# The experts' first layer in six blocks of whole weight rows

## The edit

The first layer of an expert is loaded as six blocks ("chunks") of 128 whole weight rows (12 KB for each partition, 1.57 MB) and the second layer as eight transfers of 1.18 MB (9 KB for each partition), 14 transfers in place of 16. The rounds run all six blocks of the first layer, into three banks of 512 columns, then the second layer; the column tile b holds the units from 1536 b on. ScalarE evicts three times 512 columns, transposes, bias and gelu follow by quarters. `hidden` now holds four quarters and `biased` two; `upper` lies where `xc` and `xT` lie.

```diff
+        at_h, at_att, at_x, at_elu = RING * slot, RING * slot + HEADS * D * 4, 13 * slot, 13 * slot + D * 4
+        chunk_at = (at_att, at_h, at_h + HID * 4, 5 * slot, 5 * slot + HID * 4, 5 * slot + 2 * HID * 4)
+        lower_at = (at_x, at_elu + 2 * D * 4, 0, slot, 2 * slot, 3 * slot, 4 * slot, at_elu + 5 * D * 4)
...
+            def room(i):
+
+                if i == 0:
+                    sp.wait_ge(alpha_used, HEADS)
+                elif i in (1, 2):
+                    sp.wait_ge(alpha_used, HEADS)
+                    sp.wait_ge(agg_done, 2 * HEADS)
+                elif i < CHUNKS:
+                    sp.wait_ge(used, 22 + i)
+                elif i == CHUNKS:
+                    sp.wait_ge(x_based, 1)
+                    sp.wait_ge(used, 2 * HEADS + 4)
+                elif i == CHUNKS + 1:
+                    sp.wait_ge(used, 2 * HEADS + 10)
+                elif i < LOADS - 1:
+                    sp.wait_ge(used, 28 + i - CHUNKS - 2)
+                else:
+                    sp.wait_ge(used, GNN_HALVES)
...
-                        sp.wait_ge(used, GNN_HALVES + ROUND_HALVES * (r - 1) + i + 1)
-                    sp.dma_start(half_unit(i)[:, :, :], view).then_inc(moe_in[i], 16)
+                        sp.wait_ge(used, used_after(r - 1) + i + 1)
+                    if i < CHUNKS:
+                        sp.dma_start(chunks[i][:, :], w1[e, i * P:(i + 1) * P, :]).then_inc(moe_in[i], 16)
+                    else:
+                        u, b = (i - CHUNKS) // 2, (i - CHUNKS) % 2
+                        at = b * WIDE + u * HB
+                        view = w2[e, at:at + HB, :].rearrange("(p k) c -> p k c", p=P)
+                        sp.dma_start(lowers[i - CHUNKS][:, :, :], view).then_inc(moe_in[i], 16)
...
-                def take_upper(q):
-                    act.wait_ge(used, used_in(r, UNITS.index(("up", q)) + 1))
-                    S.copy(upper[:, q % 2, :], ps[:, q % 2, 0:HB]).then_inc(upper_ready, 1)
+                def take_upper(s):
+                    act.wait_ge(up_done, 3 * r + s + 1)
+                    S.copy(upper[:, s * BANK:(s + 1) * BANK], ps[:, s, 0:BANK]).then_inc(upper_ready, 1)
...
+                for s in range(3):
+                    take_upper(s)
+                for q in range(QU):
                     gelu(q)
...
+                def up(k):
+
+                    pe.wait_ge(moe_in[k], 16 * (r + 1))
+                    for s in range(3):
+                        for b in range(2):
+                            at = b * WIDE + s * BANK
+                            last = T.matmul(ps[b * CAP:(b + 1) * CAP, s, 0:BANK], gathered[:, k, :],
+                                            chunks[k][:, at:at + BANK], start=(k == 0), stop=(k == KT - 1))
+                        if k == KT - 1 and s < 2:
+                            last.then_inc(up_done, 1)
+                    if k == KT - 1:
+                        last.then_inc(up_done, 1)
+                    else:
+                        last.then_inc(used, 1)
...
+                def turn_upper(q):
+
+                    pe.wait_ge(upper_ready, 3 * r + min(q + 1, 3))
+                    for k in range(3):
+                        last = T.transpose(ps[:, q, k * P:(k + 1) * P], upper[:, q * HB + k:(q + 1) * HB:3],
+                                           ident[:, :])
+                        if q == 0 and k == 0:
+                            last.then_inc(used, 1)
+                    last.then_inc(turned, 1)
...
+                for k in range(3, KT):
+                    up(k)
                 turn_upper(0)
-                down(0, (0,))
                 turn_upper(1)
...
                 gather(5)
-                down(2, (0,))
+                down(0)
+                turn_upper(2)
+                down(1)
                 turn_upper(3)
...
+                down(2)
                 down(3)
```

More of the change, by code:

```diff
@@ L33 @@
 SLOTS = 16
+MOE_BYTES = SLOTS * 3 * D * 4
 KEEP = 12
@@ L48 @@
 GNN_HALVES = 2 * 2 * HEADS
-ROUND_HALVES = 2 * 2 * QU
+WIDE = HID // 2
+BANK = 512
+CHUNKS = KT
+DOWN = 2 * QU
+LOADS = CHUNKS + DOWN
 EARLY = 3
@@ L52 @@
 WARM = (6, 4, 9, 13, 2, 9, 4, 6, 4, 4, 8, 20)
-SLOT_OF = (12, 9, 10, 11, 13, 5, 6, 7, 14, 8, 0, 1, 2, 3, 4, 15)
-UNITS = [("up", 0), ("up", 1), ("down", 0), ("up", 2), ("down", 1), ("up", 3), ("down", 2), ("down", 3)]
 def gnn_moe_kernel(nc, x, src, dst, gw1, gas1, gad1, gb1, gw2, gas2, gad2, gb2,
@@ L104, in gnn_moe_kernel @@
             [("eluT", [P, HEADS * KT, P])]])
-        slots = [nc.alloc_sbuf_tensor_at(f"slot{i}", [P, 3, D], f32, offset=first_slot + i * 3 * D * 4)
-                 for i in range(SLOTS)]
-        assert top[0] == first_slot + SLOTS * 3 * D * 4
+        slot = 3 * D * 4
+        slots = [nc.alloc_sbuf_tensor_at(f"slot{i}", [P, 3, D], f32, offset=first_slot + i * slot)
+                 for i in range(RING)]
+        at_h, at_att, at_x, at_elu = RING * slot, RING * slot + HEADS * D * 4, 13 * slot, 13 * slot + D * 4
+        chunk_at = (at_att, at_h, at_h + HID * 4, 5 * slot, 5 * slot + HID * 4, 5 * slot + 2 * HID * 4)
+        lower_at = (at_x, at_elu + 2 * D * 4, 0, slot, 2 * slot, 3 * slot, 4 * slot, at_elu + 5 * D * 4)
+        chunks = [nc.alloc_sbuf_tensor_at(f"chunk{i}", [P, HID], f32, offset=first_slot + at)
+                  for i, at in enumerate(chunk_at)]
+        lowers = [nc.alloc_sbuf_tensor_at(f"lower{i}", [P, 3, D], f32, offset=first_slot + at)
+                  for i, at in enumerate(lower_at)]
+        assert top[0] == first_slot + MOE_BYTES
         (rows, cf_w, cf_v, cf_t, cf_m, cf_mm, cf_s, cf_x, cf_n, cf_p, cf_b, cf_y, cf_th, cf_q, cf_r, cf_a,
@@ L124, in gnn_moe_kernel @@
         x1 = place("x1", [P, D])
-        xc = place("xc", [P, D])
+        xc, xT, upper = region([[("xc", [P, D]), ("xT", [P, KT, P])], [("upper", [P, WIDE])]])
         xn = place("xn", [P, D])
-        xT = place("xT", [P, KT, P])
-        (att_e, att_p, att_T, elu_y, elu_e, spare, h2_sb, wide_i, wide, gathered, upper, biased, hidden, y_sb, place_now,
+        (att_e, att_p, att_T, elu_y, elu_e, spare, h2_sb, wide_i, wide, gathered, biased, hidden, y_sb, place_now,
          place_T) = region([
@@ L133, in gnn_moe_kernel @@
              [("wide_i", [P, 2, P], i32), ("wide", [P, 2, P])],
-             [("gathered", [P, KT, CAP]), ("upper", [P, 2, HB]), ("biased", [P, 3, 2, CAP]),
-              ("hidden", [P, 2, 3, 2, CAP]), ("y_sb", [P, HB]), ("place_now", [P, CAP]),
+             [("gathered", [P, KT, CAP]), ("biased", [P, 2, 3, 2, CAP]),
+              ("hidden", [P, QU, 3, 2, CAP]), ("y_sb", [P, HB]), ("place_now", [P, CAP]),
               ("place_T", [P, P])]])
@@ L208, in gnn_moe_kernel @@
         gnn_in = [sem(f"gnn_in{i}") for i in range(RING)]
-        moe_in = [sem(f"moe_in{i}") for i in range(ROUND_HALVES)]
+        moe_in = [sem(f"moe_in{i}") for i in range(LOADS)]
+        up_done = sem("up_done")
         used = sem("used")
@@ L248, in gnn_moe_kernel, with used_after @@
         final_ready, out_done = sem("final_ready"), sem("out_done")
[L250 to L255, removed]
+        def used_after(r):
+            return GNN_HALVES + LOADS * r
         def blocks(t):
@@ L282, in _ @@
                         sp.dma_start(early_rows[0:1, :, j, :], vectors[0:EARLY, :].unsqueeze(0)).then_inc(early_in, 16)
-            def load_round(r, e, first=False):
[L285 to L290, removed]
-                    else:
[L292 to L305, removed]
-                    else:
-                        sp.wait_ge(used, GNN_HALVES + ROUND_HALVES * (r - 1) + i + 1)
-                    sp.dma_start(half_unit(i)[:, :, :], view).then_inc(moe_in[i], 16)
@@ new lines, in load_round @@
+            def load_round(r, e, first=False):
+                for i in range(LOADS):
+                    if first:
+                        room(i)
+                    else:
+                        sp.wait_ge(used, used_after(r - 1) + i + 1)
+                    if i < CHUNKS:
+                        sp.dma_start(chunks[i][:, :], w1[e, i * P:(i + 1) * P, :]).then_inc(moe_in[i], 16)
+                    else:
+                        u, b = (i - CHUNKS) // 2, (i - CHUNKS) % 2
+                        at = b * WIDE + u * HB
+                        view = w2[e, at:at + HB, :].rearrange("(p k) c -> p k c", p=P)
+                        sp.dma_start(lowers[i - CHUNKS][:, :, :], view).then_inc(moe_in[i], 16)
@@ L460, in round_ @@
             def round_(r, first=False):
-                def take_upper(q):
-                    act.wait_ge(used, used_in(r, UNITS.index(("up", q)) + 1))
-                    S.copy(upper[:, q % 2, :], ps[:, q % 2, 0:HB]).then_inc(upper_ready, 1)
+                def take_upper(s):
+                    act.wait_ge(up_done, 3 * r + s + 1)
+                    S.copy(upper[:, s * BANK:(s + 1) * BANK], ps[:, s, 0:BANK]).then_inc(upper_ready, 1)
                 def gelu(q):
                     act.wait_ge(biased_ready, QU * r + q + 1)
```

(61 more changed lines are left out.)

## The computation

```python
def reference(x, src, dst, ...):
    x = x + gnn(layernorm(x), [src, dst], ...)      # two GATConv layers: 8 heads of 768, then 1
    x = x + ffn(layernorm(x)[None], ...)[0]
    return x

def ffn(x, Wg, bg, W1, b1, W2, b2, Wv, bv, Wm, bm, Wo, bo, bk_scale):
    probs = softmax(x @ Wg + bg)
    top_p = max(probs, axis=-1)
    comb = one_hot(argmax(probs, -1), E) * top_p[..., None]
    h = gelu(einsum('bnd,edh->ebnh', x, W1) + b1[:, None, None, :])    # W1: 8 x 768 x 3072
    y = einsum('ebnh,ehd->ebnd', h, W2) + b2[:, None, None, :]         # W2: 8 x 3072 x 768
    ffn_out = einsum('ebnd,bne->bnd', y, comb)
    v = clip(ffn_out @ Wv + bv, -3, 3)
    gr, gi = bk_gii(v)             # a continued fraction over the 128 nodes, both ways
    ...
    return ffn_out + bk_scale * (feats @ Wo + bo)
```

## Baseline

| | |
|---|---|
| time, median of 3 | 529.17 us (528.91 to 529.7) |
| the profiled execution: its time, its span | 528.02 us, 526.2 us |
| TensorE busy | 484.2 us (92%) |
| VectorE, ScalarE, GpSimd busy | 134.2, 62.4, 35.4 us |
| queue of the weights | 189.56 MB, 91.0% of 16 engines' span |
| chain that ended last | PE 67%, DMA 19%, SyncE's queue 9%, VectorE 3% |

### One profiled run, no edit

One profiled execution on the slowest core, in us unless ns is written; L12 is line 12 of the kernel. 1 busy time (PEld: TensorE's weight loads), 2 busy tenths in 40 slices (PEclk: granted clock), 3 DMA queues, 4 the chain that ended last, 5 costly groups with the idle time before them and its releaser, 6 DMA issues.

```text
span 526.2 us, 6648 instructions
## 1 busy us (share of the span) xinstructions
PE 484.2 (92%) x2566; PEld 258.4 (49%) x2566; DVE 134.2 (25%) x354; ACT 62.4 (12%) x119; POOL 35.4 (7%) x53
## 2 busy tenths in 40 slices
PE   7999999999999999999999999888879888887982
PEld 6666676677569445444444443333334333332451
DVE  7464685446016301000100110100100010010156
ACT  0211121011001112111111110110110011010000
POOL 3431250000000401000000000000000000000000
PEclk9999999999999999999999999999999999999996
DMA  8999977864999799999999999999999999999900
GB/s 279 374 380 402 419 283 264 278 257 140 415 411 419 259 404 413 419 407 413 413 409 411 411 420 407 415 413 408 410 411 421 408 414 413 408 411 411 380 2 30
DMA packets 47132, 190.24 MB, mean 362 GB/s; under 512 B 5678, under 2 KB 5886, under 8 KB 36876
## 3 DMA queue, kind: packets, MB, share of 16 engines
q1 hardware_dynamic: 43820, 189.56, 91.0%
q10 hardware_dynamic: 2720, 0.41, 0.5%
q0 software_dynamic: 576, 0.06, 0.1%
HBM read 189.62 MB, written 0.39 MB: 361 GB/s over the span
## 4 chain that ended last, share of the span: by engine, by line
PE 67%; DMA 19%; SPq 9%; DVE 3%; issue 1%; POOL 0%; POOLq 0%; DVEq 0%
PE ps L1115 29%; DMA slot<-in_L_ffn_W 19%; PE ps L939 12%; PE ps L979 12%; SPq L308 9%; PE ps L919 3%; PE ps L967 3%; PE ps L1088 2%; PE ps L1125 2%; PE ps L1184 0%; PE ps L911 0%; PE ps L949 0%; DVE cf_w L821 0%; PE ps L998 0%; PE ps L1064 0%
## 5 line engine op out<-in xcount | busy, mean ns | idle before, releaser
L1115 PE MATMUL ps<-slot,gathered 128*64 128x384 f32 x768 | 135.0, 492 | 18.6 <-DMA slot<-in_L_ffn_W 18.6
L1115 PE MATMUL ps<-slot,hidden 128*64 128x384 f32 x768 | 135.8, 492 | 8.5 <-DMA slot<-in_L_ffn_W 8.0
L1115 PEld LDWEIGHTS ps<-slot,gathered 128*64 128x64 f32 x768 | 51.4, 136 | 94.1 <-issue 56.1
L1115 PEld LDWEIGHTS ps<-slot,hidden 128*64 128x64 f32 x768 | 52.6, 136 | 72.9 <-issue 57.1
L773 DVE TENSOR_TENSOR biased<-ps,b_T 128x384 f32<-128x384 f32 x32 | 17.8, 557 | 232.4 <-PE ps L1125 232.4
L939 PE MATMUL ps<-slot,xT 128*128 128x384 f32 x192 | 64.3, 488 | 0.0
L979 PE MATMUL ps<-slot,eluT 128*128 128x384 f32 x192 | 63.1, 486 | 0.0
L979 PEld LDWEIGHTS ps<-slot,eluT 128*128 128x128 f32 x192 | 36.0, 190 | 23.8
L939 PEld LDWEIGHTS ps<-slot,xT 128*128 128x128 f32 x192 | 35.6, 190 | 23.0 <-DMA slot<-in_L_gnn_W 0.7
L463 ACT COPY upper<-ps 128x384 f32<-128x384 f32 x32 | 15.3, 478 | 136.3 <-PE ps L1115 136.3
L467 ACT ACTIVATE hidden<-biased 128x384 f32<-128x384 f32 x32 | 16.7, 523 | 91.4 <-DVE biased L773 91.4
(11 more groups left out here) (259 smaller groups left out, 213.1 us busy)
## 6 DMA issues: line engine op xcount, KB each, us to landing
slot<-in_L_ffn_W SPq DMA_DIRECT2D x128, 1152.0 KB, 19.9
slot<-in_L_gnn_W SPq DMA_DIRECT2D x32, 1152.0 KB, 13.1
x_sb<-in_x SPq DMA_DIRECT2D x1, 384.0 KB, 3.2
out<-xc SPq DMA_DIRECT2D x1, 384.0 KB, 2.4
wv_half<-in_L_ffn_Wv ACTq DMA_DIRECT2D x2, 96.0 KB
b_rows<-in_L_ffn_b ACTq DMA_DIRECT2D x1, 96.0 KB
rows<-in_L_gnn_a_src POOLq DMA_DIRECT2D x3, 3.0 KB, 5.0
rows<-in_L_gnn_a_dst POOLq DMA_DIRECT2D x3, 3.0 KB, 5.3
```

Of the source, the lines that this page charges most:

```text
L1115: last = T.matmul(ps[b * CAP:(b + 1) * CAP, bank, 0:HB], stationary(half, k), half_unit(i)[:, k, b * HB:(b + 1) * HB], start=(first_k and ...
```

## Expected

The prediction took the transfers of the experts' weights as the bound where the change acts. From 529.2 us it took 8.4 us for seven faster loads and added 1.0 us for the restart: 521.8 us, range 518 to 526.

## Measured

Run time went down by 1.6%.

The changed kernel takes 520.58 us (519.48 to 520.73) beside 529.04 us (528.27 to 529.7) of the kernel before: ratio 0.9841, 95% interval 0.9829 to 0.9854, some 8.4 us less. Beside the 528.17 us (19 executions) of the kernel before in the later set of the experiments it is 7.6 us less. The profiled execution took 520.65 us, its span is 518.8 us, 7.4 us less than before. Granted TensorE clock: 0.991 of full speed, as before.

What follows compares the result with a forecast made beforehand.

Steps and rivals of the forecast that it cites:

- What bounds the kernel: Late rounds: weight transfers bind, DMA engines 1.00 to 1.05 busy; the chain sits on them for 20.86 us.
- The rate: First-layer loads: rate goes with row length, 401.5 to 419 GB/s; 1.2 us less for each of seven experts, 8.4 us.
- the whole loss: After the first expert's load: transfers start again after 2.7 us of matmuls instead of 2.0; 1.0 us charged with the wait.
- The restart: First expert's weights gain nothing, buffers being full before TensorE begins; the later restart of transfers costs 1.0 us.
- The pause between the layers: TensorE's new pause for eviction, transposes, bias and gelu falls into time it waits for weights anyway; no cost.
- The tail: End of the kernel: the last half unit after the last landing stays 2.18 us.
- The rival: Rate doesn't follow row length, pause leaves TensorE 2 us behind at last landing, plus later restart: about 532 us; slower 0.07.

Runs made afterwards that it cites:

- All three kernels with the new buffers: The changed kernel (520.58 us), and it with each block loaded by two transfers in 6 KB pieces (523.13 us) or 3 KB pieces (529.47 us).
- the three with the old ones: The kernel before (528.17 us), and it with first-layer half units read in 9 KB pieces (520.27 us) or 3 KB pieces of one unbroken stretch (528.07 us).

## Afterwards

### Why the prediction was right

**The main cause.** The experts' rounds are bound by the weight transfers, and the change made their contiguous pieces longer. With the new schedule and the pieces put back to 3 KB the kernel took 529.47 us (528.17 us before); with the old schedule and 9 KB pieces alone (which reads other weights than it needs, and so only measures the time) it took 520.27 us, as the whole change does (520.58 us). With the new schedule 1.57 MB took 3.91, 3.77 and 3.70 us in pieces of 3, 6 and 12 KB, so each piece costs its DMA engine about 9 ns beside its bytes; the first layer's 3 KB pieces came at 401 to 402 GB/s and its 12 KB rows come at 423 to 427 GB/s.

**What bounds the kernel.** The forecast took the transfers as the bound although TensorE was 92% busy, since the chain of waits ended in 20.86 us of transfers. That held: from 200 to 480 us the DMA engines were full in both kernels (share 1.02 before, 1.01 after), and TensorE's busy time stayed at 256 us while the weights moved at 425 in place of 412 GB/s. The last half unit of matmuls, which waits for the last transfer, starts 7.15 us earlier.

**The rate.** It was read from short stretches of one round of the trace before: 3 KB pieces at 401.5 GB/s, 9 KB pieces at 419 GB/s. The 419 was a little low: it stands for two stretches, of which one was still mostly 3 KB pieces, and 9 KB pieces alone took 2.79 us for 1.18 MB, 423 GB/s. So the forecast of 1.2 us less for each of seven experts, 8.4 us, was low for a settled round. Measured by the blocks of the first layer it is 1.31 us an expert; two late rounds of TensorE are 44.44 us apart (408.33 to 452.77 us) where they were 45.84 us (412.00 to 457.84 us), 1.4 us less, first in the changed kernel, then in the kernel before:

```profile
408.33 2.79 PE L1127 MATMUL ps<-chunk,gathered 128*64 128x512 f32 x12 [1.54 <-DMA chunk<-in_L_ffn_W]
452.77 2.79 PE L1127 MATMUL ps<-chunk,gathered 128*64 128x512 f32 x12 [1.55 <-DMA chunk<-in_L_ffn_W]
...
412.00 2.16 PE L1115 MATMUL ps<-slot,gathered 128*64 128x384 f32 x12 [0.78 <-DMA slot<-in_L_ffn_W]
457.84 2.16 PE L1115 MATMUL ps<-slot,gathered 128*64 128x384 f32 x12 [0.78 <-DMA slot<-in_L_ffn_W]
```

Call the load of each of the seven experts after the first a reload. By the landings of the packets a settled one is 1.35 us shorter (44.44 us for 45.79 us). But the first of the seven gained nothing: its last byte landed at 224.42 us, 0.46 us later than before (223.96 us). Seven times 1.35 us is 9.45 us, and the last landing came 7.12 us earlier; 1.8 of the 2.3 us between them were lost in the first reload. The forecast took 1.2 us for a reload, too little, and 1.0 us for the whole loss, too little as well; the two errors nearly cancel (7.4 us forecast; 7.4 us in the span, 7.6 us against the 19 executions of the kernel before), which is in part luck.

The Trainium skill, DMA: Bandwidth & Descriptors, section "Why small descriptors are slow (HBM only)", gives the same kind of cost, a fixed overhead of about 3 cycles for each packet. The times of 1.57 MB above agree with the kind and not with the size: at the 850 MHz of its section "Where 436 GB/s comes from" 3 cycles would be 3.5 ns, an estimate, where the runs show about 9 ns. Perfetto Trace Analysis in the Trainium skill, section "DMA Optimizations", puts significant overhead on small DMAs, under 2 KB, and advises batching, for example from 2 KB to 4 or 8 KB. Here the transfers were of 1.18 MB and more, and what counted was the piece: the same bytes took 6% longer in 3 KB pieces than in 12 KB pieces.

**The restart.** The forecast let the first expert's weights gain nothing, since the buffers are full before TensorE begins on them. That they gain nothing held. The reason was a little off: what still moved before (DMA share 0.22 from 172 to 176 us) was the end of this load, for which TensorE did not wait. The changed kernel had finished it by then (0.02), and TensorE began no earlier (173.52 us, 173.22 us before). For the restart of the transfers it charged 1.0 us: 0.7 us because the first buffer becomes free only after a block a third larger, the rest for the wait behind it. Beside the kernel with the old buffers and 9 KB pieces it was 1.0 us: in the first 24 us after the rest that kernel moved 383 GB/s and the changed kernel 366 GB/s, 0.41 MB, and its first reload landed 1.05 us earlier. The larger block explains 0.6 us of this (12 matmuls in 2.73 us in place of 2.09 us). The other 0.4 us, which the forecast did not have, is that TensorE came to the first round later (173.52 us for 173.12 us), so the 1.0 us is partly luck. All three kernels with the new buffers came to it later (173.52 to 173.85 us) than the three with the old ones (173.12 to 173.22 us); the cause of that stays open. The kernel with 9 KB pieces itself gained only 0.6 us in the first reload, where it gained 1.2 us in a settled one. The restart is why the whole change is no faster than longer pieces alone.

**The pause between the layers.** The forecast let it fall into waiting time. No waiting time was needed for it: the transposes and the next expert's gather (2.2 us) cover eviction, bias and gelu, and in an early round TensorE ran from one layer to the next without a gap. A round bound by TensorE took 36.04 us (211.20 to 247.24 us) and 36.42 us before.

**The tail.** One half unit of 2.18 us after the last landing, as forecast. The rival, that TensorE would be 2 us behind at the last landing, did not come: before its last half unit it waited 0.50 us for the last transfer.

```profile
493.49 2.16 PE L1154 MATMUL ps<-lower,hidden 128*64 128x384 f32 x12 [0.50 <-DMA lower<-in_L_ffn_W]
```

### What to carry to other kernels

Where the DMA engines are full, read the rate by the kind of transfer in one round, not as a mean: two kinds of piece at two rates are a price list for a new layout. Take the rate from the spacing of starts that wait for transfers (here 2.93 and 2.79 us for 1.18 MB): a stretch of under 3 us can hold both kinds and scatters by some per cent. Choose the order of the work so that a partition's piece is long (here 3 KB to 9 or 12 KB, 5 to 6% of the rate), but expect a larger first block to delay the moment at which its buffer is free again.

### What the runs showed of the hardware

The cost of a piece is linear from 3 KB to 12 KB: 3.91, 3.77 and 3.70 us for 1.57 MB in 512, 256 and 128 pieces over 16 engines. The records of single packets agree: one of 3, 6, 9 and 12 KB lasted 126, 238, 351 and 464 ns on the mean from 230 to 480 us, some 113 ns for every 3 KB and 13 ns besides. (Their sum is a little more than the time of the engines, a share of 1.01 to 1.03, so they overlap somewhat; the 9 ns are the cost in time.) Taking 8 pieces at 9 ns off the 3.70 us leaves 3.62 us, 434 GB/s, as an estimate of the rate without that cost. The Trainium skill, DMA: Bandwidth & Descriptors, section "Where 436 GB/s comes from", names 435.2 GB/s as the ceiling of the 16 ports, which agrees with this estimate. Twenty transfers in place of 14 for an expert, in the runs with two transfers a block, showed no cost of their own: with 6 KB pieces the blocks lie on the same line of about 9 ns a piece as without the split.
